# Opening of a 32-sequence transformer kernel: first stage of sequence 0 interleaved with the prelude, constants in three groups, extremes taken elementwise

### What is the reference?

```python
xn = (x - mu) * jax.lax.rsqrt(var + LN_EPS) * ln_gamma + ln_beta
beta = jnp.mean(jnp.abs(weight))
w_q = jnp.clip(ste_round(weight / (beta + EPS)), -1.0, 1.0)
gamma = jnp.max(jnp.abs(xn))          # over all 32 sequences
xq = jnp.clip(xn * QB / gamma, -QB + EPS, QB - EPS)
y = jnp.einsum('bsd,du->bsu', xq, w_q)
```

### What was edited?

Steps -1 and 0 leave `phases` and are written out, together with the prelude, in a function `opening` of each engine. The prelude's loops become straight code. In detail:

- The loads are in three groups with a semaphore each: `early` (7 loads) ahead of the chunks, `first` (20) behind them, `rest` (22) behind the stacking of sequence 0. `x` of sequence 0 is loaded ahead of everything.
- The tiles that the prelude borrows leave `prob` and lie in free parts of `zc` and `zs`; every chunk has its own moments.
- The extremes are running ones: `pmost` and `pleast` (128 x 1024, in `hid2` and `hid3`) take an elementwise maximum and minimum with contiguous halves of each chunk, and are folded to 128 columns at the end.
- The rows of ones of `k_st` come by two DMAs and not by DVE.
- On POOL the scaling of `h1t` and `h2t` comes behind both reductions over the partitions, and `clip_input` behind it.
- PE no longer waits for `weights_ready`.

```diff
-            for dst, src in loads:
-                sp.dma_start(dst, src).then_inc(consts_in, 16)
...
+            def opening(begin, run):     # SP
+                load_x(begin.norm.index())
+                for dst, src in early:
+                    sp.dma_start(dst, src).then_inc(early_in, 16)
+                for c in range(PRE_CHUNKS):
+                    sp.dma_start(px[c].rearrange("p (n d) -> p n d", d=D), x_chunk[c]).then_inc(pre_in[c], 16)
+                for dst, src in first:
+                    sp.dma_start(dst, src).then_inc(first_in, 16)
+                sp.wait_ge(cleared[0], 1)
+                for e in range(2):
+                    sp.dma_start(k_st[0][shift_row(e):shift_row(e) + 2, :, e, :], A["shift_ones"]).then_inc(ones_in, 16)
+                stack(0, run.first, run)
+                sp.wait_ge(xres_ready.sem, xres_ready.at(run.first))
+                load_x(run.norm.index())
+                for dst, src in rest:
+                    sp.dma_start(dst, src).then_inc(rest_in, 16)
+                stack_maxima(run, run.first)
+                sp.wait_ge(cleared[1], 1)
...
-                    for dst, op in ((pmost, ALU.max), (pleast, ALU.min)):
-                        V.tensor_reduce(out=dst[k][:, bass.ds(c, 1), 0, :]..., in_=chunk, axis=AX_X, op=op)
+            def chunk_extremes(c):       # DVE
+                dve.wait_ge(pre_normed, c + 1)
+                low, high = (px[c][:, k * PRE * D // 2:(k + 1) * PRE * D // 2] for k in range(2))
+                if c == 0:
+                    V.tensor_tensor(pmost, low, high, ALU.max)
+                    pre(V.tensor_tensor(pleast, low, high, ALU.min))
+                    return
+                for part in (low, high):
+                    V.tensor_tensor(pmost, pmost, part, ALU.max)
+                    pre(V.tensor_tensor(pleast, pleast, part, ALU.min))
+            def columns():
+                size = PRE * D // 4
+                while size >= D:
+                    V.tensor_tensor(pmost[:, 0:size], pmost[:, 0:size], pmost[:, size:2 * size], ALU.max)
+                    pre(V.tensor_tensor(pleast[:, 0:size], pleast[:, 0:size], pleast[:, size:2 * size], ALU.min))
+                    size //= 2
...                                      # by gamma, plus beta, gcol
+            def opening(begin, run):     # DVE
+                moments(...)             # sequence 0
+                value_weights()          # waits for early_in
+                chunk_moments(0)
+                chunk_moments(1)
+                pool_tokens(run, f, link)
+                chunk_moments(2)
+                values0(run, f)
+                chunk_moments(3)
+                latent_gates()           # waits for first_in
+                latent_projections(run, f)
+                chunk_extremes(0)
+                chunk_extremes(1)
+                latent_maxima(run, link)
+                for n in range(UNITS):
+                    heads_reduced(unit(run, f"max{n}"), n, nblocks, ALU.max, True)
+                moments(...)             # sequence 1
+                shift_lo(run, "mT", 0, f)
+                chunk_extremes(2)
+                chunk_extremes(3)
+                columns()
+                layer1_weights()         # waits for rest_in
+                ternary_weights()
...
+            def opening(begin, run):     # POOL
+                power(...); normed(begin, begin.norm); power_again(...); normed_again(begin.norm)
+                chunk_scales(0)
+                pool.wait_ge(first_in, 16 * len(first))
+                residual0(run, f)
+                split0(f, Links(pool, pool_link[F], f))
+                chunk_scales(1)
+                chunk_scales(2)
+                chunk_scales(3)
+                power(...); normed(run, a); power_again(...); normed_again(a)
+                G.partition_all_reduce(wall[:], wcol[:], P, RADD)
+                pool.wait_ge(cols_ready, 2)
+                G.partition_all_reduce(gall[:], gcol[:], P, RMAX)
+                scaled_weights()         # waits for rest_in; h1t, h2t
+                pool.wait_ge(weights_ready, 1)
+                clip_input(run, f)
...
+            def opening(begin, run):     # ACT
+                clear(0)
+                transposes0(run, f)
+                operands0(run, f)
+                for c in range(PRE_CHUNKS):
+                    chunk_normed(c)
+                shift_part(run, "mT", 0)
+                clear(1)
...
-            pe.wait_ge(weights_ready, 1)
-            pe.wait_ge(scaled, 2)
+            def opening(begin, run):     # PE: first stage, in the order
+                ...                      # xT, project0, values, latent, max0 to max5, mT
```

More of the change, by code:

```diff
@@ L75, in shape_constants @@
     c["no_shift"] = np.zeros((2, HP, T), bf)
+    c["shift_ones"] = np.ones((2, HP, T), bf)
     sel = np.zeros((P, H, P), np.float32)
@@ L584, in _ @@
-            dve.wait_ge(zeros_set, 3)
-            for e in range(2):
-                V.memset(k_st[0][shift_row(e):shift_row(e) + 2, :, e, :], 1.0)
-            dve.wait_ge(consts_in, 16 * len(loads))
-            V.tensor_reduce(out=wcol[:], in_=w_tern, axis=AX_X, op=ALU.add, apply_absolute_value=True).then_inc(cols_ready, 1)
-            V.tensor_tensor(w3t[:], w3t[:], bc(s3.unsqueeze(1), [P, HC, D]), ALU.mult)
-            n_pre[0] = 3 * PRE_CHUNKS
-            V.scalar_tensor_tensor(w1t[:], w1t[:], 0.5, r1, ALU.mult, ALU.mult)
@@ new lines, in latent_gates, with chunk_moments @@
+            def latent_gates():
+                dve.wait_ge(first_in, 16 * len(first))
+                gate_columns(w_rout[:, 0:D], 2 * LD, gate_r, w_rout[:, D:D + H])
+                gate_columns(b_rout[:, 0:D], P, gate_r, b_rout[:, D:D + H])
+                V.tensor_reduce(out=wcol[:], in_=w_tern, axis=AX_X, op=ALU.add, apply_absolute_value=True).then_inc(cols_ready, 1)
+            def chunk_moments(c):
+                dve.wait_ge(pre_in[c], 16)
+                for n in range(PRE):
+                    last = V.bn_stats(pst[c][:, n, :], px[c][:, n * D:(n + 1) * D])
+                pre(last)
+                for n in range(PRE):
+                    last = V.bn_aggr(pmv[c][:, n, :], pst[c][:, n, :])
+                last.then_inc(pre_var, 1)
@@ L1031, in _ @@
-            pool.wait_ge(consts_in, 16 * len(loads))
-            for w, scale in ((h1t, r3), (h2t, r4)):
-                G.tensor_tensor(w[:], w[:], bc(scale.unsqueeze(1), [P, HC, HID]), ALU.mult).then_inc(scaled, 1)
-            pool.wait_ge(cols_ready, 1)
-            G.partition_all_reduce(wall[:], wcol[:], P, RADD).then_inc(all_ready, 1)
-            pool.wait_ge(cols_ready, 2)
-            G.partition_all_reduce(gall[:], gcol[:], P, RMAX).then_inc(all_ready, 1)
+            chained = [0]
@@ L1038, in _, with scaled_weights @@
+            def scaled_weights():
+                pool.wait_ge(rest_in, 16 * len(rest))
+                for w, scale in ((h1t, r3), (h2t, r4)):
+                    G.tensor_tensor(w[:], w[:], bc(scale.unsqueeze(1), [P, HC, HID]), ALU.mult)
             d4 = lambda a: a[:].rearrange("p k (h d) -> p (k h) d", d=HD)
@@ L1806, in iteration @@
                     output(run)
+            def opening(begin, run):
+                f = run.first
+                pe.wait_ge(early_in, 16 * len(early))
+                pe.wait_ge(xf_ready.sem, xf_ready.at(f))
+                transposed(misc(run, "xT"), [xn[:, 0, :], xn[:, 1, :], xf[:, 0, :], xf[:, 1, :]])
+                project0(run)
+                pe.wait_ge(values_set, 1)
+                project_values0(run)
+                pe.wait_ge(first_in, 16 * len(first))
+                project_latent(run, f)
+                latent_scores(run, f)
+                pe.wait_ge(ones_in, 2 * 16)
+                pe.wait_ge(stacked[0].sem, stacked[0].at(f))
+                for n in range(UNITS):
+                    scores_by_query(unit(run, f"max{n}"), 0, n, (win0, win1))
+                unit(run, "max5").wait_drained(pe)
+                maxima_t(misc(run, "mT"), 0)
+            opening(*opening_runs)
             phases(pe, iteration)
```

268 lines of the change are left out of this document (129 added, 139 removed).

### Where does the old version spend its time?

How to read it: one execution, slowest core, us unless ns; L and a number is a source line. 1 busy time by engine, 2 the same in 40 slices (tenths; PEclk the granted TensorE clock), 3 DMA queues, 4 the chain that set the end, 5 groups by cost and what they waited for, 6 DMA issues and landing times.

```text
span 2091.3 us, 48769 instructions
## 1 busy us (share of the span) xinstructions
PE 1870.7 (89%) x16288; PEld 1501.5 (72%) x16288; DVE 1702.5 (81%) x3442; ACT 1716.0 (82%) x2260; POOL 1094.5 (52%) x1212
## 2 busy tenths in 40 slices
PE   0165899999999999999999999999999999999987
PEld 0044678777777777778777777777777777777776
DVE  8347888898888888888888888988888888988851
ACT  7122789888888889888888889888888898888888
POOL 3233655555566655555566655555566555555432
PEclk9978899999999999999999999999999999999999
DMA  7112233332332233322332233322332233322110
GB/s 209 43 44 71 65 77 85 87 78 64 76 86 68 62 85 83 86 68 63 86 86 63 66 86 83 86 66 66 86 81 65 69 83 86 84 63 69 45 44 6
DMA packets 302305, 155.14 MB, mean 74 GB/s; under 512 B 14384, under 2 KB 298288, under 8 KB 302256
## 3 DMA queue, kind: packets, MB, share of 16 engines
q1 hardware_dynamic: 302256, 154.50, 29.4%
HBM read 82.62 MB, written 71.30 MB: 74 GB/s over the span
## 4 chain that ended last, share of the span: by engine, by line
PE 57%; DVE 24%; issue 12%; ACT 4%; DMA 1%; DVEq 1%; SPq 0%; POOL 0%; ACTq 0%; POOLq 0%
PE pu L1659 8%; DVE zc L861 5%; PE pu L1511 4%; PE pu L1477 4%; PE pav L1477 3%; PE pav L1534 3%; PE pu L1534 2%; PE pav L1511 2%; PE pav L1485 2%; PE pm L1641 2%; PE pm L1554 2%; PE pu L1497 2%; PE pu L1485 1%; PE pav L1537 1%; PE pav L1649 1%
## 5 line engine op out<-in xcount | busy, mean ns | idle before, releaser
L1130 POOL TENSOR_TENSOR zs<-zc,zs 128x1024 f32<-128x1024 f32 x192 | 450.6, 2361 | 134.2 <-ACT zc L1330 134.2
L1043 POOL TENSOR_TENSOR rs<-ve,mhalf 128x2 f32<-128x2 f32 x64 | 45.4, 709 | 415.7 <-DVE ve L646 405.0
L1659 PE MATMUL pu<-hid,h1t 128*128 128x256 f32 x1024 | 243.5, 381 | 0.0
L1659 PE MATMUL pu<-hid,h2t 128*128 128x256 f32 x1024 | 237.7, 380 | 1.2 <-DVE zc L861 1.2
L1329 ACT ACTIVATE zs<-zc,mhalf 128x1024 f32<-128x1024 f32 x192 | 218.5, 1138 | 0.4
L1330 ACT ACTIVATE zc<-zc,phalf 128x1024 f32<-128x1024 f32 x192 | 217.9, 1135 | 0.0
L1659 PEld LDWEIGHTS pu<-hid,h2t 128*128 128x128 f32 x1024 | 187.1, 190 | 24.5 <-DVE zc L861 1.4
L1354 ACT ACTIVATE zs<-zs 128x1024 f32<-128x1024 f32 x192 | 201.4, 1049 | 2.0
L1659 PEld LDWEIGHTS pu<-hid,h1t 128*128 128x128 f32 x1024 | 186.2, 192 | 21.2
L1477 PE MATMUL pu<-k_st,q_st 128*128 128x256 bf16 (+1 forms) x1152 | 170.6, 253 | 32.5 <-DVE zc L861 16.6
L1348 ACT ACTIVATE zs<-zs 128x1024 f32<-128x1024 f32 x192 | 197.5, 1044 | 0.0
(11 more groups left out here) (276 smaller groups left out, 5305.3 us busy)
## 6 DMA issues: line engine op xcount, KB each, us to landing
scr<-parts SPq DMA_DIRECT2D x256, 192.0 KB, 2.4
q_st<-scr SPq DMA_DIRECT2D x128, 256.0 KB, 3.9
scr<-parts SPq DMA_DIRECT2D x128, 128.0 KB, 2.4
k_st<-scr SPq DMA_DIRECT2D x64, 256.0 KB
k_st<-scr SPq DMA_DIRECT2D x32, 512.0 KB, 5.1
x<-in_L_attn_x SPq DMA_DIRECT2D x32, 128.0 KB, 3.3
out<-xold SPq DMA_DIRECT2D x32, 128.0 KB, 1.8
q_st<-m_t SPq DMA_DIRECT2D x128, 4.0 KB
```

Source lines behind the costliest of these rows:

```text
L1130: G.tensor_tensor(zs[:, c], zc[:, c], zs[:, c], ALU.add).then_inc(sum_done.sem, 1)
L1659: last = PE.matmul(u.ap[:, c * T:(c + 1) * T], w[:, k, c * P:(c + 1) * P], src[:, k, :], start=(k == 0), stop=(k == HC - 1))
```

### How fast was the old version?

| | us |
|---|---|
| median of 3 runs | 2095.78 (2094.93 to 2097.41) |
| the profiled execution | 2092.99 |
| its span | 2091.3 |
| PE busy in the span | 1870.7 (89%) |
| DVE, ACT, POOL busy | 1702.5 (81%), 1716.0 (82%), 1094.5 (52%) |
| mean granted clock of PE | 0.983 of full speed |

### Faster or slower?

Faster: a run takes 1.5% less time than it did.

| | before | after | ratio after / before |
|---|---|---|---|
| median | 2095.53 us (2094.93 to 2097.41, 4 runs) | 2063.94 us (2062.59 to 2064.26, 4 runs) | 0.985 (0.983 to 0.986) |
| profiled execution, span | 2092.99, 2091.3 | 2064.26, 2062.5 | |
| mean granted clock of PE | 0.983 | 0.977 | |

The kernel is 31.6 us faster; 40 were forecast. The measured 2063.94 us lies within the forecast's range (2043 to 2069), but above the 2050 to 2061 that the forecast gave its likeliest case. The profiled executions differ by 28.7 us, because before's lies 2.5 under its median and after's is the longest of its four. The traces have to explain these 28.7.

The account below looks back on a forecast made before the run. Two successive chains of little parallelism, the prelude and sequence 0's first stage, were taken to bound the start; POOL's clip near 89 would release step 1 40 us earlier: 2092.99 less 40 is 2053, plus 2.8 gives 2056, range 2043 to 2069.

Parts of the forecast that it names:

- likeliest case: Whole kernel: POOL's clip near 89 releases step 1, 40 us gained, 2056 us, spread 2050 to 2061; chance 0.50.
- rival B: Opening: DVE and POOL block each other, `wall` at 78, clip near 97, time 2062 to 2066; chance 0.22.
- 128x1024 elementwise, pace: DVE's extremes: one elementwise operation estimated at 1.14 us from the slope between 128x256 and 128x512.
- six maxima: DVE's second half: six maxima of 1.23 us with PE waits of some 1.2 between them, ending at 55.5.
- Loads: Start of the opening: issues of 0.43 us and a gap each, chunk 0 at 11.3, `first` landing near 26.
- Collisions of DVE and POOL: DVE beside POOL's norm of sequence 1: 2 us added for collisions, putting `gcol` at 73.
- The gap behind the reduction: POOL behind `gall`: idle between 4.0 and 7.4 us, middle of 5.7 taken.
- The tail: POOL behind `gall`: scalings of `h1t` and `h2t`, 9.05 us, now bare on the path, then the clip, ending at 89.
- A: Opening: `first` at 22, gap of 4.0, no collisions, so 8 to 11 us less, 2045 to 2048; chance 0.15.
- C: DVE's extremes: the elementwise form is no faster, 2.3 us instead of 1.14 per operation, time 2070; chance 0.08.
- D: Loop: steps slower through PE's lower granted clock; at 2 us per step the time is 2108; chance 0.03.

Follow-up runs that it names:

- Experiment 7: After, with only the load of layer 0's `b_out` moved from group `first` to `early`, so POOL's residual waits for `early` alone; 2055.86 us, ratio 0.982.
- experiment 3: After, with the extremes back as strided `tensor_reduce` with one input; 2066.48 us, ratio 0.986.
- experiment 1: Before, with only the extremes changed to the elementwise form on contiguous halves; 2096.04 us, ratio 1.000.
- experiment 5: After, with both reductions over the partitions taken from POOL and done on PE, with a maximum on DVE; 2056.70 us, ratio 0.981.
- experiment 4: After, with the 20 loads of group `first` issued ahead of chunks 2 and 3; 2061.34 us, ratio 0.983.
- experiment 2: After, with the scaling of `h1t` and `h2t` moved from POOL to DVE, behind the ternary weights; 2057.51 us, ratio 0.981.
- experiment 8: After, with the scaling of `h1t` and `h2t` on DVE in step 1, behind the clip; 2057.33 us, ratio 0.982.
- after run again: The changed kernel, unedited, run once more on the same chip as the later edits; 2065.07 us, ratio 0.986.
- Experiment 10: After with `h1t`/`h2t` scaled by DVE in step 1, plus a small POOL operation between `gall` and the wait for ternary weights; 2056.16 us in one run.
- experiment 6: After, with `first` ahead of chunk 2, `h1t`/`h2t` scaled on DVE behind the ternary weights, and partition reductions on PE; 2048.67 us, ratio 0.978.
- experiment 9: After, with `b_out` loaded early, partition reductions on PE, and `h1t`/`h2t` scaled by DVE in step 1; 2041.35 us, ratio 0.974.

### Why was the prediction right, and where its sizes failed?

The mechanism was right: the clip sets the start of step 1, the second stage follows it, and the loop pays nothing worth a rival's size. The likeliest case was 11.3 us too early for the profiled execution (2053 against 2064.26), and the median lies outside that case's own spread (2050 to 2061). The range holds it because it was made wide enough for rival B. Step by step:

| step | forecast | measured in after | |
|---|---|---|---|
| scales of chunk 0 | 20.6 | 20.3 | right |
| `first` on chip | 26 | 31.9 | 6 late: SP's issues |
| parts of sequence 0 | 30 | 38.6 | also 2.5 of hold |
| scales of chunk 1 | 34.7 | 42.7 | as the row above |
| first score | 43 | 52.05 | the same |
| 128x1024 elementwise, pace | 1.14 | 1.14 to 1.25 | right, or up to 0.1 more |
| six maxima, end | 55.5 | 62.4 | 6.9 late, less than the first score's 9, since no waits of PE stood between them |
| `gcol` | 73 | 77.7 | the maxima were 6.9 late; the 2 for collisions weren't needed on DVE |
| POOL's norm of sequence 1 | 5 to 6 | 12.7 | the hold |
| `gall` done | 73.6 | 82.65 | 4.5 more than `gcol`: POOL not ready |
| idle behind `gall` | 5.7 | 7.05 | 1.35 |
| both scalings, clip | 9.65 | 9.5 | right |
| `xa_t` of step 1 | 89 | 99.2 | 10.2 |
| `xa_t` of step 1 to `attend` | 6.4 | 7.4 | 1.0 more; in before 7.7 |
| `xa_t` of step 1 to the end | 1963 | 1963.3, 1966.4 | right to within the 3 us of two executions |

The sum closes: 4.7 (`gcol`) + 4.4 (`gall` behind it) + 1.35 (the gap) - 0.2 (the tail) = 10.2.

*Loads.* The term "Loads" failed in a size. SP's issues were priced at 0.43 us, from rows with no 1 MB chunk just ahead. Behind two or more of them an issue took 3.0 to 3.7 us. Experiment 7 shows what POOL's wait for the group was worth, 6.9 to 8.7 us at `xa_t`.

*Collisions of DVE and POOL.* The forecast gave them 2 us, on DVE, where none were needed, and nothing on POOL, whose norm took 12.7 us in place of 5 to 6. The full price stood in rival B (2062 to 2066, with `wall` at 78 and the clip near 97; measured 81.9 and 98.6). B has the mechanism; that it has the time as well is partly luck. Its own sum does not come out: with `wall` and `gall` at 78, the forecast's 0.6 + 5.7 + 9.05 + 0.6 give a clip at 94, not 97, and a time near 2061. It held the norm by 9 us where 6.9 were measured, and it had neither the late loads nor the gap of 7.05; these filled the place. The row of L646 had shown a hold on DVE's side only; experiment 3 shows it on POOL's, and experiments 1 and 5 on DVE's at two operations' full length.

*The gap behind the reduction.* From the two bounds, 4.0 and 7.4, I took the middle. Measured are 7.05, 6.67, 6.77, 7.35 and 7.35 (after twice, experiments 3, 4 and 7): the upper bound, counted from the reduction's end, was the right reading. The 4.0 was an operation whose operand came while the gap already ran. Experiments 2 and 8 show that this overlap isn't certain.

*The tail.* "Here it is bare" was right. Taken off POOL, the 9.0 us gave 5.4 and 6.2 at `xa_t` in experiments 2 and 8, against after run again: the idle time behind `gall` grew from 6.67 to 9.98 and 9.51, which takes 3.3 and 2.8 back. Most of that is the wait of 2.4 for the ternary weights that the scaling had covered.

*Smaller slips in the sums.* The slope of 0.238 us per 256 elements makes 0.95 for 1024, not 0.94. Six maxima of 1.23 with 1.2 between each two would end near 60, not at 55.5; as measured they ran back to back, so the slip did no harm.

*Rivals.* A needed `first` at 22, a gap of 4.0 and no collisions; they came at 31.9, 7.05 and 4.4. C is refuted by the pace of 1.14 to 1.25 us. D is refuted in size: a loop step lasts 59.11 us in place of 59.05, some 1.4 us over the loop, and the steps ahead of it are as much shorter (from `xa_t` of step 1 to that of the last sequence it is 1770.3 us, in before 1770.5).

*The median.* The forecast of 2056 was 7.9 below the median, less than the 11.3 of the profiled execution: I had added 2.8 because before's profiled execution lay that far under its median, while after's lies 0.3 over its own.

What stays open: the 0.06 us per loop step. It is in both executions of after (59.11), in experiments 4, 7 and 10 (59.11 to 59.12) and 3 (59.22), and absent (59.03 to 59.06) in 1, 2, 5, 6, 8 and 9. It does not go with the scaling of `h1t` on POOL ahead of the clip: 5 has that and the short step, 10 has the long step without it. Experiment 10 differs from 8, which has the short one, by a single small operation in the opening.

### What carries over to other kernels?

Work put beside other work is only hidden if the two engines can run at once: here DVE's operations with two SBUF inputs and POOL's stopped each other for up to their full length, so look for what runs beside each, and price a moved operation by the neighbours that run back to back beside it (8.96 us for 0.49), not by itself. A wait for a whole group of loads in front of an operation that needs one of them, and a long operation between the last reduction and the instruction that the pipeline waits for, were worth 7 to 9 and 5 to 8 us at `xa_t` here; both are found by asking, of each engine on the path, what its queue holds ahead of the needed instruction. Gains of single edits need not add: against after run again, the three edits of experiment 6 give 3.7, 7.6 and 8.4 us of time one by one (19.7) and 16.4 together, the three of experiment 9 give 25.3 and 23.7. Each edit moves work into another neighbourhood.

### What did the runs show of the hardware that was not expected?

- The hold goes both ways and has no small share: two DVE operations of 0.49 us together took 8.96 beside two POOL scalings, one of 0.68 took 4.98, and POOL's operations of 0.20 to 0.24 took 0.81 to 1.09, one of 1.15 took 3.64. Reduces on DVE leave POOL at 0.20 and 1.58. DVE operations with one input are not all free of it: beside a POOL window in experiment 9 DVE's `tensor_scalar` on `b_qk` took 0.68, in after 0.22.
- POOL stands idle 5.5 to 5.8 us before the first `partition_all_reduce` and 6.7 to 7.4 before the first ordinary operation behind the last one. The Trainium skill (GPSIMD Engine Reference, Instruction dispatch) gives about 6 us, measured 5.95, for code loading at the first call of a freshly loaded kernel. The idle times before the reduction agree nearly; those behind it are 1 us longer, and what they consist of no run here shows.
- A wait in the queue can lie ahead of this time and not beside it: 9.98 and 9.51 with the clip's wait first, 6.92 with a small operation first. In before, a wait of 3.4 us lay beside it (7.41).
- The issue of a DMA behind two or more of 1 MB took 2.59 to 3.70 us, where 0.43 to 1.12 is common.
